# Quarters of the array for the output matmuls of a linear attention

## What was changed

Each matmul of `outs` becomes two, by its tokens: t = 0 takes the first 64 of the 128 tokens, t = 1 the last 64. The stationary operand is then 64 partitions by 64 columns, and its result has 64 partitions of PSUM, 0 to 63 or 64 to 127. With f and t each matmul has one quarter of the array of its own. A call has 16 matmuls in place of 8, thus 32 passes in place of 16. The moving operand (66 columns) is the same for both t. Results, banks, semaphores and the order of the calls are the same.

```diff
-                        for f in range(2):
-                            at = slice(2 * C * f, 2 * C * (f + 1))
-                            ins = pe.matmul(opair[:, f, n * (2 * h + a):n * (2 * h + a + 1)],
-                                            eqk[at, r, 2 * i + a, h * P:(h + 1) * P], ctxo[at, r % 2, 2 * i + a, :],
-                                            start=True, stop=True)
+                        for t in range(2):
+                            ts = slice(2 * C * t, 2 * C * (t + 1))
+                            for f in range(2):
+                                at = slice(2 * C * f, 2 * C * (f + 1))
+                                ins = pe.matmul(opair[ts, f, n * (2 * h + a):n * (2 * h + a + 1)],
+                                                eqk[at, r, 2 * i + a, h * P + 2 * C * t:h * P + 2 * C * (t + 1)],
+                                                ctxo[at, r % 2, 2 * i + a, :], start=True, stop=True)
```

## What the kernel has to compute

```python
q = softmax(q over the head's channels) * scale
k = softmax(k over the tokens)
context = einsum('bhdn,bhen->bhde', k, v)
out = einsum('bhde,bhdn->bhen', context, q)
out = einsum('bhwc,cd->bhwd', out, w_out) + b_out
x = x + layernorm(out)
```

## The kernel as it stood

| | us |
|---|---|
| median of 3 runs | 95.7 |
| the three runs | 95.36, 95.70, 97.48 |
| the profiled execution's own time | 95.35 |
| its span | 93.6 |
| TensorE busy in the span (matmuls) | 83.0 |
| VectorE busy | 64.3 |
| ScalarE busy | 54.1 |
| GpSimd busy | 41.0 |

### Profiler output for the unedited kernel

The page is one execution under the profiler, slowest core; times in us unless marked ns, Lnnn a source line. Parts: engine busy times, 40 slices in busy tenths (PEclk is TensorE's granted clock), DMA queues, the critical chain, the costliest instruction groups (busy, mean ns, idle before and its releaser), DMA issues.

```text
span 93.6 us, 2567 instructions
## 1 busy us (share of the span) xinstructions
PE 83.0 (89%) x962; PEld 60.0 (64%) x962; DVE 64.3 (69%) x174; ACT 54.1 (58%) x163; POOL 41.0 (44%) x79
## 2 busy tenths in 40 slices
PE   5997599999999997979999989989998986888950
PEld 1344475778687667668867758667896835566730
DVE  5879928758759996695695199288358557766670
ACT  5065979184174189563925664862758965556620
POOL 5700585230586969656148833342997020000030
PEclk9999999999999999999999999999999999999999
DMA  1644000000000000000000001010000200000035
GB/s 26 106 75 66 9 0 0 7 0 14 0 0 7 0 0 3 0 7 0 0 0 7 0 0 56 7 36 20 0 7 28 84 0 0 0 0 0 7 93 134
DMA packets 8444, 1.87 MB, mean 20 GB/s; under 512 B 7376, under 2 KB 8432, under 8 KB 8432
## 3 DMA queue, kind: packets, MB, share of 16 engines
q1 hardware_dynamic: 7904, 1.58, 8.2%
q10 hardware_dynamic: 528, 0.13, 0.5%
HBM read 0.66 MB, written 0.52 MB: 13 GB/s over the span
## 4 chain that ended last, share of the span: by engine, by line
PE 71%; DVE 15%; ACT 7%; issue 4%; DVEq 0%
PE pair L1732 8%; PE pair L1365 7%; PE pair L1478 6%; PE pair L1200 6%; PE pair L1440 4%; PE pair L1330 4%; ACT warm L855 3%; PE pair L1417 3%; DVE max_b L919 3%; PE pair L1412 3%; PE pair L1295 3%; DVE max_b L921 3%; PE pair L1447 2%; DVE z L947 2%; PE pair L1301 2%
## 5 line engine op out<-in xcount | busy, mean ns | idle before, releaser
L653 ACT ACTIVATE eqk<-pair 128x512 f32<-128x512 f32 x16 | 8.7, 600 | 4.8 <-PE pair L1314 4.6
L1149 DVE TENSOR_SCALAR pair<-wxT,bn_sc 128x256 f32<-128x256 f32 x14 | 7.5, 546 | 3.7 <-ACT warm L855 3.0
L1732 PE MATMUL pair<-warm,w_bd 128*128 128x124 f32 (+3 forms) x44 | 7.9, 302 | 2.1 <-DVE pair L1149 0.8
L1365 PE MATMUL pair<-ctxo,eqk 64*128 64x66 f32 x128 | 8.9, 278 | 0.5 <-DVE z L947 0.5
L1200 PE MATMUL pair<-idle_b 128*128 128x512 bf16 x23 | 8.2, 459 | 1.1 <-DVE idle_b L876 1.1
L1365 PEld LDWEIGHTS pair<-ctxo,eqk 64*128 64x128 f32 x128 | 7.8, 187 | 2.0 <-issue 1.2
L482 POOL TENSOR_TENSOR z<-z 128x512 f32<-128x512 f32 x4 | 5.1, 1268 | 8.8 <-DVE z L947 8.7
L693 ACT ACTIVATE eqk<-pair 128x384 f32<-128x384 f32 x16 | 6.9, 494 | 3.4 <-PE pair L1459 3.4
L1732 PEld LDWEIGHTS pair<-warm,w_bd 128*128 128x128 f32 x44 | 5.9, 188 | 4.5 <-ACT warm L855 3.2
L855 ACT ACTIVATE warm<-pair 128x124 f32<-128x124 f32 (+2 forms) x20 | 5.1, 276 | 3.7 <-PE pair L1732 3.7
L919 DVE TENSOR_REDUCE max_b<-pair 128x16 bf16<-128x512 f32 x8 | 5.5, 684 | 2.0 <-PE pair L1272 1.9
(11 more groups left out here) (208 smaller groups left out, 207.8 us busy)
## 6 DMA issues: line engine op xcount, KB each, us to landing
x_tok<-in_x_dram SPq DMA_DIRECT2D x8, 64.0 KB, 2.5
eqk<-t SPq DMA_DIRECT2D x8, 64.0 KB, 2.2
out_dram<-out_tok SPq DMA_DIRECT2D x1, 256.0 KB, 2.7
out_dram<-out_tok SPq DMA_DIRECT2D x1, 128.0 KB, 2.3
out_dram<-out_tok ACTq DMA_DIRECT2D x1, 128.0 KB, 2.6
w_raw<-in_L_conv_w_qkv_dram SPq DMA_DIRECT2D x1, 48.0 KB, 2.4
wout_sb<-in_L_conv_w_out_dram SPq DMA_DIRECT2D x1, 16.0 KB, 2.1
brow<-in_L_conv_b_out_dram SPq DMA_DIRECT2D x1, 16.0 KB, 3.0
```

Source lines behind the costliest of these rows:

```text
L653: act.activation(eqk[:, r, g], bank[g][:], ACT.Exp).then_inc(s_expA, 1)
L1149: dve.tensor_scalar(parts[s][:, :, 0:RPC * CHUNKS].rearrange("p c (r h j) -> p c r h j", r=RPC, h=HALVES), wxT[:].rearrange("p (c r) (h m ...
L1365: ins = pe.matmul(opair[:, f, n * (2 * h + a):n * (2 * h + a + 1)], eqk[at, r, 2 * i + a, h * P:(h + 1) * P], ctxo[at, r % 2, 2 * i + a, : ...
L1732: pe.matmul(part(c, s), vT_bd, src, start=False, stop=True, skip_group_check=True).then_inc(s_pre[c], 1)
```

## Timing with the edit

Change in run time: -0.71%.

The changed kernel takes 94.86 us (median of five runs, 94.70 to 94.93) where the kernel before takes 95.70 (95.36 to 97.67): the ratio is 0.9929 [0.9914, 0.9945], 0.7% faster. The forecast was 94.2. The profiled execution took 94.73 with a span of 93.0 us; against 95.35 and 93.6 before that is 0.62 less, and the sum had said 1.23. (Runs that last over 1.5% more than the fastest of their kernel are left out of the ratios; most of them have a lower mean granted clock than the others, 0.885 to 0.980, some have not, and of the three profiles of such runs, those of the first, sixth and eighth experiments, only times ahead of the clock's fall in mid-execution are used.)

The account below looks back on a forecast made before the run. TensorE, busy 89% of the span, mattered in general, the changed line holding 7% of its chain. Three calls at 0.41 gave 1.23: 95.35 - 1.23 = 94.1, named as 94.2 us; own range 93.7 to 94.6, whole range 93.5 to 95.8.

Parts of the forecast that it names:

- the sum: Adding what each of the eight `outs` calls brings to the end of the kernel: 1.23 us come through.
- what a call costs: One `outs` call: the step to the next call's first start falls from 1.04 to 0.63, saving 0.41 us.
- Round 0.058: In an `outs` call, four quarter passes side by side take 0.058 us, set by load and stream, instead of 0.112.
- the gap behind the call: Some 0.2 us at the change of tile shape before and after an `outs` call, said to stay.
- which calls count: `outs(0,1)`, `outs(1,0)` and `outs(2,1)` gain 0.41 us each; the other five calls gain 0.
- Three waits: TensorE's waits behind `outs(0,0)`, for `ctxo`, and before `max_b(1,0)` (0.5 to 0.6), where saved time goes.
- that before `outs(2,1)`: TensorE's wait for VectorE's z before `outs(2,1)`, to grow longer than 0.49 us.
- the pair that might flip: VectorE's `gain(0)` after a GpSimd instruction: distance shrinks from 0.13 to about 0.03; a flipped order frees 0.40 us more.
- the base of the sum: The saving was taken off the profiled 95.35 us, giving 94.1, with `outs` read from 18.57 on.
- the time that was named: Whole kernel: 94.2 us, named because two of three runs before were at 95.36 and 95.70.
- No gain, a pace of its own: Rival: passes of an `outs` call start 0.025 us apart, saving 0.06 per call, 0.2 in all, 95.1; chance 0.16.
- Slower, quarters that share rows take turns: Rival: in `outs`, t = 0 and t = 1 alternate, 0.8 us more per call, 100.3 to 101.9; chance 0.11.

Follow-up runs that it names:

- before again (1): The kernel before, run again with no edit; ratio 0.9982 [0.9949, 1.0015].
- sixth: The kernel before with one idle matmul instead of three at the start; ratio 1.0084 [1.0031, 1.0137].
- Experiment 8: The changed kernel with all matmuls of t = 0 first, then all of t = 1; ratio to the kernel before 0.9961, median 95.01.
- experiment 11: The changed kernel with the loops of f and t exchanged, f outside; ratio to the kernel before 0.9896, median 94.57.
- Experiment 4: The kernel before with only calls (0,1), (1,0) and (2,1) of `outs` in quarters; ratio 0.988 [0.9843, 0.9918], median 94.6.
- five calls (7): The kernel before with only the calls (0,0), (1,1), (2,0), (3,0) and (3,1) in quarters; ratio 1.0005 [0.9983, 1.0027].
- eighths (12): The changed kernel with four parts of 32 tokens instead of two of 64, 64 passes per call; ratio to the kernel before 1.0046, median 96.16.
- before, padded (3): The kernel before with 64 more matmuls in a branch that is never taken; ratio 1.0011 [0.9983, 1.0038].
- after again (2): The changed kernel, run again with no edit; ratio to the kernel before 0.9876 [0.9835, 0.9918], median 94.73.
- the extended kernels: The kernel before and the changed kernel, each with 24 more idle matmuls ahead of everything on TensorE; 101.24 us and 99.84.

## Looking back

### Why the prediction was right or wrong, point by point

**Right: what a call costs.** Round 0.058, last start 0.48 after the first, step 0.63, 0.41 saved: all four as computed. The sum of the last is right in part by luck. The first of the seven steps isn't a full round, it was 0.162 and is 0.108; it gives 0.05, the other six 0.32, and with 0.02 lost to the staggered starts the last start comes 0.36 earlier, not 0.41. The missing 0.05 came from the gap behind the call, 0.20 before and 0.15 now, of which the prediction said that it stays. Experiment 8, in which the four quarters seldom work together, falls back to 0.91 for the step; experiment 11, in which they do, has 0.63 again. The call's length was given as 0.75 and is 0.70, because a pass of the new form lasts 0.218 and I had kept the 0.27 of the old one; nothing hangs on that.

**Right: which calls count.** Three calls, 1.23. Experiment 4 has 1.12 from these three, 7 has 0.07 from the other five, the full change 1.19 to 1.20. Three waits came where they were named: for `exp_a` behind `outs(0,0)` (0.19 at 20.39), for `ctxo` (0.25 at 32.96), and before `max_b(1,0)`, 0.64 for 0.5 to 0.6. For the last the profile names no releaser; that it is for uT_b is read from the cast, which ends at 46.26, 0.10 ahead of the start, as it does before (46.87 and 46.97). One wait did not: that before `outs(2,1)` was to grow beyond 0.49 and is 0.48. TensorE waits 0.43 earlier in its list instead, at 34.43, for VectorE's `tn`; no call is gained or lost by that.

**Right: the pair that might flip.** `gain(0)` takes 0.87 still, with GpSimd's 0.72 0.13 ahead of it (31.35 and 31.48) as before. The distance I expected to shrink didn't, because GpSimd's step moved by the same 0.88 from `outs(0,0)` as VectorE's. It gave neither gain nor loss.

**Wrong: the base of the sum.** The step that failed is "95.35 - 1.23 = 94.1 by the profiled execution": it takes for granted that `outs(0,0)` starts at 18.57 again, and the marks I named for the profile after say so ("with `grams(1,0)` still at 21.2", "`outs(0,1)` at 22.2"). I looked at everything from 18 to 48 us and at nothing before it, as the change does nothing there. But this part is not fixed. It started at 19.15 here, and the 0.58 is half of what the change saves. Over the profiled executions that have the start of the kernel as it was, in order of the length of the row of three idle matmuls, with the moment at which the clock goes up by the trace's clock events:

| kernel | transposes of x | three idle matmuls | clock up at | `outs(0,0)` | distance |
|---|---|---|---|---|---|
| three calls (4) | 3.96 | 0.81 | 3.89 | 18.81 | 14.85 |
| eighths (12) | 4.36 | 0.83 | 4.87 | 19.15 | 14.79 |
| five calls (7) | 3.71 | 0.95 | 4.47 | 18.52 | 14.81 |
| before | 3.75 | 1.07 | 4.74 | 18.57 | 14.82 |
| before, padded (3) | 3.96 | 1.14 | 5.09 | 18.78 | 14.82 |
| after again (2) | 4.24 | 1.16 | 5.41 | 19.08 | 14.84 |
| f outside (11) | 3.79 | 1.32 | 5.30 | 18.78 | 14.99 |
| after | 3.95 | 1.49 | 5.99 | 19.15 | 15.20 |
| before again (1) | 3.98 | 1.49 | 6.70 | 19.43 | 15.45 |
| t outside (8) | 3.86 | 1.49 | 13.94 | 20.84 | 16.98 |

Two things set the start, and neither is in what was changed. The first transposes start between 3.71 and 4.36, each time 0.04 to 0.05 after the first tokens have landed by the trace. And the clock's rise costs nothing as long as the idle row stays at 1.16 or below (14.79 to 14.85), then 0.15 to 2.2 more, and the more the later it comes. (The 2.2 are the eighth experiment's, where three further idle matmuls at 10.62 still took 1.49.) Kernels with the change and without it lie mixed in this table, so the 0.58 is scatter between executions: 0.20 from the landing and 0.38 from the clock. With it the sum closes: 95.35 - 1.23 + 0.58 = 94.70, measured 94.73.

**Wrong: the time that was named.** The 94.2 stands 1.5 below the median of 95.7, though the sum gave 1.23: the profiled execution of before, 95.35, was at the fast end of its own runs (95.36 to 95.70 for those in the ratio), and the sum was made from it. The difference of 1.23 belongs to the median as well, which gives 94.5. Four measured ratios of kernels that have all of the gain (0.9929, 0.9876, 0.9880, 0.9896) average 0.9895, 1.0 us, where 1.2 is 0.9874; each has an interval of plus or minus 0.15 to 0.4 us. The first session, 0.7%, lies below that mean. The measured 94.86 is outside of the forecast's own range (93.7 to 94.6), which the start, late by 0.58 in the profiled execution, is enough to explain, and inside of the whole one (93.5 to 95.8).

**The rivals.** *No gain, a pace of its own*: fell. 32 passes start in 0.48, 0.0155 apart, and 64 in 0.64, 0.010 apart. The Trainium skill, "TensorE: Matmul & The Clock Gate", section "Wait — 56ns, not 53.3ns?", gives a floor of about 25 ns from start to start; by an estimate from that figure a call would need 31 x 0.025 = 0.78 to its last start. The measurement, 0.48, decides against it for passes in separate tiles. *Slower, quarters that share rows take turns*: fell. With neighbours on the same rows a call takes the same 0.70 (experiment 11), where taking turns would need 1.7. The Trainium skill, the same page, section "Part 3: Packing small matmuls — row/col tiling", lets a load overlap matmuls in flight only when their row group differs; the 0.70 of experiment 11 doesn't agree. *More comes through*: no profile shows it.

**Open.** Why all five executions of the first session lie within 0.23 of each other at a late start, when those of other sessions spread as much around a lower value; a start seems to be alike within a session, but only one execution of each has a trace. Whether the 0.2 between the mean of the ratios, 1.0, and the 1.2 of the traces is more than scatter; the extended kernels, 1.40 apart, lie on the other side. What put the clock's rise off to 12.91 and 13.94 in two executions. And the stops and the slower second half of a call in experiment 12. No kernel tried beats the changed one: three calls (94.60), f outside (94.57) and the full change again (94.73) can't be told apart.

### What to carry to other kernels

When several small stationary tiles fit on the array at once, a round costs the longer of load and stream of one tile, not their number: cut the side that is longer until both are equal (here 0.051 and 0.056), keep tiles that run together next to each other in the list, and stop there, because more pieces gave less per call and brought stops of TensorE. Then ask of each call who is late next: three of eight carried all of the gain. And before a difference of under 1% is put down to a change, split the span at the first instruction that the change touches: the part behind it repeated to 0.1 us between executions, the part ahead of it varied by 0.9 and once by 2.3.

### What the runs showed of the hardware that I had not expected

- Passes of 64 x 32 tiles start 0.010 us apart on average, 64 in 0.64 us, but the first 32 within 0.25 and the last 32 in 0.38; of 64 x 64 tiles 0.0155, 32 in 0.48.
- Adjacent quarters go four at a time (0.70 per call), quarters that stand 16 passes later in the list mostly don't (0.98).
- The clock's rise at the start of the program comes at a different moment in each execution: at 3.89 to 6.70 us, once at 13.94, with the same list of TensorE ahead of it (the same three idle matmuls take 0.81 to 1.49).
- In the kernel with 64 passes per call TensorE stopped twice, for 0.20 and 0.60 us, without a releaser and with no DMA packet moving.
